# Row number products split out of the shared expert's first layer, and the collection's loads, splits and scaled parts reordered

## The edit

The second layer-one product is cut in two parts of six matmuls, with the rank counts between them; the one-hot products move ahead of all four `shared_out`; GpSimd's first, unused gather goes to a buffer of its own and no longer waits for the first layer. In the collection, one load per row block replaces two, the first `turn_hi` stands ahead of the second `normalise`, ScalarE's weight split is cut in halves one and two places later, and VectorE's scaled low parts and weight split stand two places later. The load of the second Chebyshev weights is issued behind the second spill.

```diff
             for m in range(NB):
-                for c in range(TOP):
-                    sp.dma_start(mixed[c][:, m, :], y_dram[c * N + m * P:c * N + (m + 1) * P, :]).then_inc(x_ld[m], 16)
-            sp.wait_ge(shared_done, NB)
-            load_cheb(1)
+                sp.dma_start(mixed[:, :, m, :], y_dram[0:TOP * N, :].rearrange("(c n) d -> n c d", c=TOP)[m * P:(m + 1) * P, :, :]).then_inc(x_ld[m], 16)
             for m in range(NB):
                 sp.wait_ge(x_summed, NB + m + 1)
                 sp.dma_start(x_spill[:, m, :], x[:, m, :]).then_inc(spilled, 16)
+                if m == 1:
+                    load_cheb(1)
...
             pool.wait_ge(rows_stored, 16 * NB)
-            pool.wait_ge(h_done, 4)
-            nc.gpsimd.indirect_dma_start(xs[:, XS - 1, :], None, x_dram, bass.IndirectOffsetOnAxis(number_i[:, 0:1], 0))\
+            nc.gpsimd.indirect_dma_start(tried[:, :], None, x_dram, bass.IndirectOffsetOnAxis(number_i[:, 0:1], 0))\
                 .then_inc(gathered[XS - 1], 16)
...
+            def cheb_hi_part(k):
+                act.wait_ge(wc_ld, 32)
+                ks = slice(k * KD // 2, (k + 1) * KD // 2)
+                op = nc.scalar.activation(wc_hi[1][:, ks, :], wc_raw[:, ks, :], ACT.Copy)
+                if k == 1:
+                    op.then_inc(wchi_done, 1)
...
             for m in range(NB + 4):
+                if m == 1:
+                    turn_hi(2, 0)
                 if m < NB:
                     normalise(2, m, x[:, m, :])
-                if 1 <= m <= NB:
+                if 2 <= m <= NB:
                     turn_hi(2, m - 1)
...
-                if m == 4:
-                    cheb_hi(1, 1)
+                if m in (5, 6):
+                    cheb_hi_part(m - 5)
...
-            for m in range(NB + 5):
+            for m in range(NB + 7):
...
-                    dve.wait_ge(x_ld[m], 16 * (1 + TOP))
+                    dve.wait_ge(x_ld[m], 32)
...
-                if m >= 5:
-                    dve.wait_ge(b_done, m - 4)
+                if m >= 7:
+                    dve.wait_ge(b_done, m - 6)
                     nc.vector.engine_nop().then_inc(xw_taken, 1)
-                    scaled_lo(0, m - 5, 0)
-                if m in (NB - 2, NB - 1):
-                    cheb_lo(1, m - NB + 2)
+                    scaled_lo(0, m - 7, 0)
+                if m in (NB, NB + 1):
+                    cheb_lo(1, m - NB)
...
-            hidden_part(2)
+            hidden_part(2, 0, 6)
 
             pe.wait_ge(chosen_ready, 1)
...
             last.then_inc(ranked, 1)
+            hidden_part(2, 6)
             hidden_part(3)
+            pe.wait_ge(relu_done, 3)
+            pe.wait_ge(onehots_ready, 1)
+            for j in range(CHUNKS):
+                last = mm(bank[2][:, 0:2 * BLKS], oh_slot[:, j // 2, :, j % 2], ids[:, j, :, :].rearrange("p c n -> p (c n)"), j == 0, j == CHUNKS - 1)
+            last.then_inc(ids_done, 1)
...
             pe.wait_ge(b12_ready, 2)
-            pe.wait_ge(relu_done, 3)
-            shared_out(0)
-            pe.wait_ge(onehots_ready, 1)
-            for j in range(CHUNKS):
-                last = mm(bank[2][:, 0:2 * BLKS], oh_slot[:, j // 2, :, j % 2], ids[:, j, :, :].rearrange("p c n -> p (c n)"), j == 0, j == CHUNKS - 1)
-            last.then_inc(ids_done, 1)
             pe.wait_ge(relu_done, 4)
-            for m in range(1, EARLY):
+            for m in range(EARLY):
                 shared_out(m)
```

More of the change, by code:

```diff
@@ L244, in build @@
         ws2_lo = at("ws2_lo", [P, FB, D], F32R, U + 116)
-        mixed = [at(f"mixed{c}", [P, NB, D], F32, U + 48 + 16 * c) for c in range(TOP)]
+        mixed = at("mixed", [P, TOP, NB, D], F32, U + 48)
         T = U + 80
@@ L264, in build @@
         moved = at("moved", [1, BLKS], F32, T + 11.25)
+        tried = at("tried", [P, D], F32, T + 12)
         wc_hi = [at(f"wc_hi{i}", [P, KD, D], F32R, U + (0, 96)[i]) for i in range(2)]
@@ L1258, in _ @@
                 if m < NB:
-                    dve.wait_ge(x_ld[m], 16 * (1 + TOP))
+                    dve.wait_ge(x_ld[m], 32)
                     dve.wait_ge(x_summed, m + 1)
                     for c in range(TOP):
-                        last = nc.vector.scalar_tensor_tensor(x[:, m, :], mixed[c][:, m, :], pair[:, 3 + c, m:m + 1], x[:, m, :], ALU.mult, ALU.add)
+                        last = nc.vector.scalar_tensor_tensor(x[:, m, :], mixed[:, c, m, :], pair[:, 3 + c, m:m + 1], x[:, m, :], ALU.mult, ALU.add)
                         if c == 0:
@@ L1453, in mm, with product @@
                 return nc.tensor.matmul(out_ap, lhsT, rhs, start=start, stop=stop)
-            def product(out_ap, terms):
-                for n, (a, c) in enumerate(terms):
+            def product(out_ap, terms, first=0, after=None):
+                for n in range(first, len(terms) if after is None else after):
+                    a, c = terms[n]
                     last = mm(out_ap, a, c, n == 0, n == len(terms) - 1)
@@ L1622, in _, with hidden_part @@
                 turn(1, m - 4)
-            def hidden_part(j):
+            def hidden_part(j, first=0, after=None):
                 f, half = j % FB, j // FB
@@ L1635, in hidden_part @@
                 pe.wait_ge(ln_lo, NB + 4 * half + 4)
-                product(bank[GCN_BANKS[j]][:, :], t).then_inc(h_done, 1)
+                last = product(bank[GCN_BANKS[j]][:, :], t, first, after)
+                if after is None:
+                    last.then_inc(h_done, 1)
             def gate_logits(m):
```

## The program it belongs to

```python
x = x + L0_gnn(layernorm(x))           # dense graph layer, adj @ (x @ W) + bias
# the mixture: each row goes to its TOP = 2 best of 8 experts, and all to a shared expert
weights, selected = top_k(xn @ Wg + bg, 2); weights = softmax(weights)
out = sum_k weights[k] * (relu(xn @ W1[selected[k]] + b1) @ W2[selected[k]] + b2)
x = x + out + 0.5 * (relu(xn @ Ws1 + bs1) @ Ws2 + bs2)
# Chebyshev graph layer, 8 terms: T_k = 2 L T_(k-1) - T_(k-2), out = sum_k T_k @ W[k]
x = x + L1_gnn(layernorm(x))
x = x + L1_ffn(layernorm(x))           # product in fp8 values
```

## The kernel as it stood

| | before |
|---|---|
| median of 3 runs | 684.96 us (684.69 to 685.69) |
| profiled execution: its time, its span | 686.26 us, 684.5 us |
| mean granted TensorE clock | 0.973 |
| TensorE busy | 633.3 us (93%) |
| VectorE busy | 373.9 us (55%) |
| ScalarE busy | 204.2 us (30%) |
| GpSimd busy | 186.4 us (27%) |
| chain that ended last, TensorE's share | 78% |

### Its profile

How to read it: one execution, slowest core, us unless ns; L and a number is a source line. 1 busy time by engine, 2 the same in 40 slices (tenths; PEclk the granted TensorE clock), 3 DMA queues, 4 the chain that set the end, 5 groups by cost and what they waited for, 6 DMA issues and landing times.

```text
span 684.5 us, 9034 instructions
## 1 busy us (share of the span) xinstructions
PE 633.3 (93%) x3367; PEld 522.9 (76%) x3368; DVE 373.9 (55%) x601; ACT 204.2 (30%) x324; POOL 186.4 (27%) x226
## 2 busy tenths in 40 slices
PE   3799999989999978899999999999999999996945
PEld 2688778868999856788888888888888888885831
DVE  7999477679654468623323422422423423365967
ACT  2466645537333415610111111111111111103241
POOL 5633674136554344120020020020020020025212
PEclk9999999899999998999999999999999999998987
DMA  6031252627474656202001001001010010220006
GB/s 216 33 123 71 89 186 78 230 69 271 143 258 129 256 197 235 92 1 62 0 4 59 1 9 52 0 17 44 0 28 33 0 48 14 70 87 28 16 2 123
DMA packets 28830, 57.75 MB, mean 84 GB/s; under 512 B 3348, under 2 KB 8230, under 8 KB 28664
## 3 DMA queue, kind: packets, MB, share of 16 engines
q1 hardware_dynamic: 24456, 43.86, 18.7%
q0 software_dynamic: 4336, 13.37, 6.4%
HBM read 39.66 MB, written 17.56 MB: 84 GB/s over the span
## 4 chain that ended last, share of the span: by engine, by line
PE 78%; DVE 8%; DMA 4%; issue 4%; ACT 3%; POOL 2%; SPq 0%; DVEq 0%; POOLq 0%; ACTq 0%
PE bank L1453 73%; PE bank L1467 2%; DMA wc_raw<-wc_in 1%; PE bank L1704 1%; DMA bias<-bias_in 1%; DVE oh_rows L969 1%; PE bank L1505 1%; DVE qtmp_x L1373 1%; DVE oh_cols L969 1%; DMA mixed<-y_dram 1%; PE bank L1733 1%; DVE xq L1378 1%; DVE stats L925 1%; ACT xh L720 1%; ACT wc_hi L708 1%
## 5 line engine op out<-in xcount | busy, mean ns | idle before, releaser
L1453 PE MATMUL bank<-c_hi,AT 128*128 128x512 f32 x448 | 176.0, 393 | 0.0
L1453 PE MATMUL bank<-c_lo,AT 128*128 128x512 f32 x448 | 175.5, 392 | 0.0
L708 ACT ACTIVATE c_hi<-b,degs 128x512 fp32r<-128x512 f32 x56 | 40.5, 724 | 259.5 <-DVE b L1290 259.2
L1290 DVE SCALAR_TENSOR_TENSOR b<-bank,degs,b 128x512 f32<-128x512 f32 x56 | 42.0, 750 | 120.9 <-PE bank L1453 116.9
L1453 PE MATMUL bank<-wc_hi,xT_hi 128*128 128x512 f32 x256 | 101.3, 396 | 2.2 <-DVE xT_lo L931 2.0
L1453 PE MATMUL bank<-wc_lo,xT_hi 128*128 128x512 f32 x256 | 100.5, 393 | 0.0
L1453 PE MATMUL bank<-wc_hi,xT_lo 128*128 128x512 f32 x256 | 100.4, 392 | 0.0
L1453 PEld LDWEIGHTS bank<-c_hi,AT 128*128 128x128 f32 x448 | 85.0, 190 | 17.6
L1453 PEld LDWEIGHTS bank<-c_lo,AT 128*128 128x128 f32 x448 | 84.8, 189 | 17.6
L611 POOL TENSOR_TENSOR wc_lo<-wc_raw,wc_hi 128x2048 fp32r<-128x2048 f32 x6 | 27.6, 4606 | 251.2 <-ACT wc_hi L708 251.2
L1285 DVE TENSOR_TENSOR b<-bank,b 128x512 f32<-128x512 f32 x56 | 38.6, 689 | 89.1 <-PE bank L1453 89.0
(11 more groups left out here) (251 smaller groups left out, 1036.5 us busy)
## 6 DMA issues: line engine op xcount, KB each, us to landing
exp_raw<-w_in SPq DMA_DIRECT2D x16, 512.0 KB, 5.9
wc_raw<-wc_in SPq DMA_DIRECT2D x8, 1024.0 KB, 5.4
at_dram<-at_stage SPq DMA_DIRECT2D x16, 256.0 KB, 2.2
AT<-at_dram SPq DMA_DIRECT2D x8, 512.0 KB, 5.8
mixed<-y_dram SPq DMA_DIRECT2D x16, 256.0 KB, 5.5
x<-x_in SPq DMA_DIRECT2D x8, 256.0 KB, 6.9
x_dram<-xrows SPq DMA_DIRECT2D x8, 256.0 KB, 2.0
x_spill<-x SPq DMA_DIRECT2D x8, 256.0 KB, 4.0
```

The lines of the kernel that those rows point to most:

```text
L708: nc.scalar.activation(out_ap, in_ap, ACT.Copy, scale=scale).then_inc(done, 1)
L1290: return nc.vector.scalar_tensor_tensor(bs[i][:, m, :], bank[4 + m % banks][:, :], degs[:, factor, m:m + 1], bs[i][:, m, :], ALU.mult, ALU ...
L1453: return nc.tensor.matmul(out_ap, lhsT, rhs, start=start, stop=stop)
```

## Timing with the edit

Faster: a run takes 0.66% less time than it did.

| | before | after |
|---|---|---|
| median of 6 runs each | 685.37 us (684.69 to 686.50) | 681.31 us (680.26 to 682.60) |
| ratio | | 0.9934, 95% interval 0.9920 to 0.9948 |
| profiled execution: its time, its span | 686.26 us, 684.5 us | 682.02 us, 680.3 us |
| mean granted TensorE clock | 0.973 | 0.970 |
| TensorE / VectorE / ScalarE / GpSimd busy | 633.3 / 373.9 / 204.2 / 186.4 us | 633.4 / 373.3 / 203.8 / 185.9 us |

The kernel is faster by 4.1 us in the medians, and by 4.5 us by the ratio, whose interval holds 3.6 to 5.5 us (0.52% and 0.80% of 685.37). The engines do the same work; what went is time in which TensorE waited, so its share of the chain rose.

The account below looks back on a forecast made before the run. The prediction took TensorE to bound both changed stretches except where it waits. It summed 0.2 (row numbers) + 2.0 (both waits) + 0.2 (earlier first high part) = 2.4 us, so 682.5 us, range 681.3 to 684.1.

Parts of the forecast that it names:

- the late places: Collection: weight split and scaled low parts placed later are done before the first step needs them; both TensorE waits go, 2.0 us.
- nothing would come back later: Behind the collection: the Chebyshev steps are TensorE's alone, so the gain is kept.
- the two waits: Collection: TensorE's waits for low parts, 1.54 and 0.45 us, come from ScalarE's and VectorE's queues and go: 2.0 us.
- The earlier first product: Collection: the earlier first high part starts the products about 0.2 us sooner.
- The row numbers: Rank counts between layer-one matmuls: VectorE's chain to the one-hots starts some 1.6 us earlier; expected gain 0.2 us.
- the gathers hardly bind: Ahead of the first expert block: its transposes ran at 150.89, straight behind the last shared product, so gathers hardly bind.
- the wait ahead of the one-hot products: Row numbers: moving the shared product trades TensorE's 1.00 us wait for one estimated at about 1 us.
- The merged loads: Collection: the merged loads move the same bytes and are given no gain.
- The strongest way to the other side: Collection: a 512 KB load lands some 2 us later and late scaled low parts delay the first step; about 687 us; slower 0.06.

## Afterwards

### Why the prediction was half right

The direction and the main mechanism held; the forecast of 2.4 us was too small against 4.1 us in the medians (4.5 by the ratio, with an interval of 3.6 to 5.5).

**The main cause is the late places of the collection's side work.** The prediction said that ScalarE's weight split and VectorE's scaled low parts and weight split stood ahead of the transposed low parts that TensorE needed, and that both waits would go if they stood later. That is what happened. With these places alone, and all else as before, the stretch from the collection's third transposes to the first propagation product (the scaled parts times the graph's matrix) took 27.37 us instead of 29.88, the same as with the whole change (27.39), and the kernel took 683.03 us against 685.36. The stretch repeats: it is 27.37 to 27.39 us in the four traces with the late places and 29.86 to 30.73 in the four without. The forecast that nothing would come back later held too: the late scaled parts held up no product. ScalarE's and VectorE's places were only moved together, so the share of each is not shown. For the first wait, the trace of before points to VectorE:

```profile
276.09 0.58 ACT L708 ACTIVATE xT_hi<-bank 128x512 fp32r<-128x512 f32 x1
...
276.93 1.53 DVE L1262 SCALAR_TENSOR_TENSOR x<-mixed,pair,x 128x512 f32<-128x512 f32 x2
...
279.31 0.66 DVE L931 TENSOR_TENSOR xT_lo<-bank,xT_hi 128x512 fp32r<-128x512 f32 x1
```

The high part was done at about 276.67, but VectorE came to the low part only at 279.31, behind a scaled low part, half of the weight split (275.79) and the last block's sum (276.93).

**The step that failed is a term: the two waits were put at 2.0 us, by the idle times in the rows (1.54 and 0.45 us).** They cost 2.5 us; why TensorE waited was right, what it cost was not. Idle time in these rows begins at the modelled end of the matmul before. The transposes ahead of the two waits, before:

```profile
277.89 0.60 PE L1467 MATMUL bank<-ident,xh 128*128 128x128 f32 x4
...
282.89 0.60 PE L1467 MATMUL bank<-ident,xh 128*128 128x128 f32 x4
```

The first of them start at 277.89 and their row lasts 0.60 us, so it ends at 278.49; but wherever nothing waits, the next product starts 0.35 or 0.36 us behind the start of the transposes (265.08 to 265.43, for one). The product that started at 280.03 could have started at 278.24: 1.79 us were lost. The second, 283.94 instead of 283.24, lost 0.70. Together that is 2.49 us, what the stretch lost. The Trainium skill's page "Perfetto Trace Analysis", section "Identifying the Most-Contended Engine", says that matmul busy time is not a good measure of how near a kernel is to its roofline, because pipelined matmuls look smaller in the trace. This trace agrees that the rows mislead, but the other way: rows of 0.39 us start every 0.23 us, so they overlap and look longer than what they cost.

**The earlier first product, from ScalarE making the first high part ahead of the second normalisation, was put at 0.2 us and measured 0.59 us in the traces.** The trace of before shows a wait of 0.25 us ahead of it. But the first product started 1.36 us behind the second transposes, and with the high part early 0.77 us: the matmuls then follow without a break, so here too the wait's row understates the loss. What this part is worth in time is not settled: with it alone the kernel took 684.69 us against 685.36, no measurable difference, and its trace shows TensorE waiting more further on (1.90 us where it had waited 1.54, and a third wait of 0.17); the whole change without it took 681.99 us against 685.77.

**The row numbers, with the rank counts in the middle of the second layer-one product, were put at 0.2 us and gave 0.35 to 0.37 us in the traces of this part alone and of the whole change.** It was right that the earlier chain would hardly reach the end: 1.94 us earlier at its start, it brought the first block's product only 0.35 us earlier with the row numbers alone. It was also right that the gathers hardly bind. The second block's transposes had waited 0.77 us for their gather, and after the change they do not, but the first product starts 2.16 to 2.20 us behind the first block's transposes in all eight traces, so that wait cost nothing. What the prediction had wrong is the wait ahead of the one-hot products, 1.00 us before: it estimated about 1 us again, and it was 0.71 us with the row numbers alone and 0.60 us with the whole change. The gain is small but repeats: the stretch from the transposition ahead of the second layer-one product to the first block's first product is 17.93 to 17.99 us in the three traces with this part and 18.30 to 18.41 in the five without. With this part alone the kernel took 684.57 us against 685.36, which the runs can't tell from no gain.

**The merged loads were given nothing, and that held.** With them alone the kernel took 686.32 us against 685.36 (ratio 1.0007, interval 0.9990 to 1.0023, so no difference that the runs can tell), and VectorE's second sum started 10.11 us behind the last block's copy instead of 10.13. The strongest way to the other side, a late first load, did not come: the first sum came 0.08 us later.

With the terms as measured, 2.5 + 0.6 + 0.4 = 3.5 us; the interval's near end is 3.6, the medians differ by 4.1. The rest, 0.6 us in the medians, stays open. The traces of the whole change and of before differ by a further 0.55 us in the first Chebyshev product (4.45 instead of 5.00 us), where the granted clock rises from 0.50 to 1.00. That cannot be put down to the change: with the row numbers alone, where this code is as before, the product took 3.92 us. Noise has its share too: the forecast went by a median of 684.96 us over three runs of the kernel before, and three more runs made it 685.37.

### What to carry to other kernels

A wait of the bounding engine that comes from another engine's queue can be removed by order alone: find what stands in that queue ahead of the wanted result but is needed only later, and move it behind. Price such a wait by the distance between starts, against the same pair of instructions where nothing waits, not by the idle time of the row. Starting the work ahead of a full queue earlier showed no gain here as long as the queue was full, and what it adds once the queue is relieved stayed open. A chain that starts 2 us earlier is worth only what the next binding event leaves of it.

### What the runs showed of the hardware

TensorE's clock fell where the engine had just been busy. After the change the granted clock was 1.00 (the 2.4 GHz level) from 60 to 120 us, in which TensorE was busy for 58.23 us, and 0.57 between 120 and 128 us, which puts most of that at the 1.2 GHz level. The fall came in the middle of gate products with 8 and 16 output columns, whose rows then started every 0.21 us instead of 0.11. Matmuls of 512 columns started every 0.43 us there and every 0.23 us at the higher level.

```profile
120.25 0.27 PE L1461 MATMUL bank<-wg_hilo,xT_hi 128*128 128x16 f32 x1
120.37 0.36 PE L1461 MATMUL bank<-wg_hilo,xT_lo 128*128 128x8 f32 x1
120.59 0.36 PE L1461 MATMUL bank<-wg_hilo,xT_hi 128*128 128x16 f32 x1
...
126.28 0.63 PE L1461 MATMUL bank<-xT_hi,ws_hi 128*128 128x512 f32 x1
126.71 0.62 PE L1461 MATMUL bank<-xT_lo,ws_hi 128*128 128x512 f32 x1
127.13 0.42 PE L1461 MATMUL bank<-xT_hi,ws_lo 128*128 128x512 f32 x1
```

In the profile of before, with the same code, the lower level lasted there from 121.4 to 124.6 us, and from the transposes ahead of these gate products to the next transposes 6.62 us passed instead of 8.22, 1.6 us less. The Trainium skill's page "TensorE: Matmul & The Clock Gate", section "What's actually happening", says that the number of slow matmuls differs between runs of one kernel; the eight traces, of kernels with the same twelve matmuls there, agree, with 3.92 to 5.20 us for the collection's first product, and 3.92 to 5.00 us among the five in which the order ahead of it is as before. A difference of a microsecond between the spans of two single traces is therefore no evidence on a change; a difference in one stretch is, where it repeats over several traces.
